# Three by-image attentions of a four-layer network: the out projection by tokens, and the third layer's attention as units with jobs

### Which function is being tuned?

```python
q = (x @ Wq + bq).reshape(B, S, H, key_dim).transpose(0, 2, 1, 3)
k = ((x @ Wk + bk) * scaling).reshape(B, S, H, key_dim).transpose(0, 2, 1, 3)
v = x @ Wv + bv
g = x @ Wg + bg
qr = q * cos + _rotate_every_two(q) * sin
kr = k * cos + _rotate_every_two(k) * sin
vr = v.reshape(B, S, H, head_dim).transpose(0, 2, 1, 3)
qk = jnp.einsum('bhsd,bhtd->bhst', qr, kr) * mask
denom = jnp.clip(jnp.abs(jax.lax.stop_gradient(qk).sum(-1, keepdims=True)), 1.0, None)
qk = qk / denom
out = jnp.einsum('bhst,bhtd->bhsd', qk, vr).transpose(0, 2, 1, 3)
mu = out.mean(-1, keepdims=True)
var = ((out - mu) ** 2).mean(-1, keepdims=True)
out = (out - mu) / jnp.sqrt(var + 1e-05)
out = out.reshape(B, S, H * head_dim)
out = jax.nn.silu(g) * out
return out @ Wo + bo
...
h = h + _L2_attn_ref(_layernorm(h, axis=-1), ...)
h = h + _L2_ffn_ref(_layernorm(h, axis=-1), ...)
```

### What does the change do?

`attention` goes and `retention` comes. In it the 32 units follow each other without a break; between them stand jobs, each with one PSUM bank out of a ring of two: projections of the next chunk (q, k, their swapped forms sq and sk, v, g), the turn back of an image (back) and the out projection of two images (out). ScalarE makes all masked copies of the queries (`widen`), formerly shared by three engines, and copies the sums unit by unit. In all three by-image attentions the out projection now has the tokens as its rows: the weights move with 256 columns, and the product lands token by token, so VectorE adds it to h and takes the statistics in the attention itself (`add_rows`). The out bias is added to all of h at the start of each of these stages. Their boundaries no longer turn back, add or take statistics (`added`). Three bias rows of 256 are added to the rows that are loaded to all partitions; the buffer rows_in of the last stage lies in yT now.

```diff
-def boundary(nc, core, first=None, final=None, kept=None, ahead=(), rows_to=None, made=None, by_place=False):
+def boundary(nc, core, first=None, final=None, kept=None, ahead=(), rows_to=None, made=None, by_place=False, added=False):
...
                 pe.wait_ge(core.consts_in.sem, 32)
-            for i in range(IMAGES if made is None and first is None else 0):
...
                         nc.vector.bn_aggr(core.moments[:, j - 1, :], core.stats[:, j - 1, :])
-            for i in range(IMAGES if made is None else 0):
...
-            dve.wait_ge(core.h_ready.sem, core.h_ready.value(0, IMAGES))
-            nc.vector.bn_stats(core.stats[:, IMAGES - 1, :], h[:, IMAGES - 1, :]).then_inc(core.stats_ready.sem, 1)
-            dve.wait_ge(core.stats_ready.sem, core.stats_ready.value(0, IMAGES))
-            nc.vector.bn_aggr(core.moments[:, IMAGES - 2, :], core.stats[:, IMAGES - 2, :])
-            nc.vector.bn_aggr(core.moments[:, IMAGES - 1, :], core.stats[:, IMAGES - 1, :])
-            dve.drain()
+            if not added:
+                dve.wait_ge(core.h_ready.sem, core.h_ready.value(0, IMAGES))
+                nc.vector.bn_stats(core.stats[:, IMAGES - 1, :], h[:, IMAGES - 1, :]).then_inc(core.stats_ready.sem, 1)
+                dve.wait_ge(core.stats_ready.sem, core.stats_ready.value(0, IMAGES))
+                nc.vector.bn_aggr(core.moments[:, IMAGES - 2, :], core.stats[:, IMAGES - 2, :])
+                nc.vector.bn_aggr(core.moments[:, IMAGES - 1, :], core.stats[:, IMAGES - 1, :])
+                dve.drain()
...
-    if made is None:
+    if made is None and not added:
         core.back_ready.close(IMAGES if first is None else IMAGES // 2)
-    core.h_ready.close(IMAGES)
...
-def attention(nc, core, ctx, layer):
+def retention(nc, core, ctx):
...
+    ring = [4, 7]
+    by_step = {s: [] for s in range(UNITS + 8)}
+    for c in range(CHUNKS):
+        if c + 1 < CHUNKS:
+            for at, found in {0: [("q", 0), ("q", 1)], 1: [("k", 0), ("k", 1)], 2: [("sq", 0), ("sq", 1), ("v", 0)],
+                              3: [("sk", 0), ("sk", 1), ("v", 1)], 4: [("v", 2), ("g", 0)], 6: [("v", 3)],
+                              7: [("g", 1), ("g", 2)], 9: [("g", 3)]}.items():
+                by_step[c * PER + at] += [(name, m, c + 1) for name, m in found]
+        for i in range(G):
+            by_step[c * PER + 2 * i + 6].append(("back", i, c))
+        for half in range(2):
...
+            def claim(job):
+                name, m, c = job
+                if job in place_of:
+                    j, n = place_of[job], len(ring)
+                    if j >= n:
+                        done(pe, S.bank_free[j % n], j // n)
+                    else:
+                        done(pe, S.g_ready, (1, G)[j])
...
+            def turn_back(job):
+                _, i, c = job
+                claim(job)
+                done(pe, gated, G * c + i + 1)
+                for t in range(OK):
+                    last = nc.tensor.transpose(bank(job)[:, t * R:(t + 1) * R], scaled[:, i % 2, t * P:(t + 1) * P], ident[0:R, 0:R])
+                last.then_inc(S.projected.sem, 1)
...
+            def out_rows(job):
+                _, half, c = job
+                claim(job)
+                done(pe, S.o_copied, G * c + 2 * (half + 1))
+                wo = weight(core, "o2", OK)
+                for b in range(2):
+                    i = 2 * half + b
+                    for k in range(OK):
+                        last = nc.tensor.matmul(bank(job)[0:R, b * D:(b + 1) * D], oT[:, k, i * R:(i + 1) * R], wo[:, k, :],
+                                                start=k == 0, stop=k == OK - 1)
+                last.then_inc(S.projected.sem, 1)
...
+            def unit_values(u):
+                c, m, i = u // PER, u % DK, u % PER // DK
+                done(pe, S.weights_ready, u + 1)
+                if u < 2:
+                    done(pe, S.g_ready, u + 2)
+                if u % PER == 0:
+                    done(pe, S.vals_ready, G * (c + 1))
+                if u >= 2:
...
+            for s in range(steps):
+                if s < UNITS:
+                    unit_scores(s)
+                for job in by_step[s]:
+                    makers[job[0]](job)
+                if LAG <= s < UNITS + LAG:
+                    unit_values(s - LAG)
...
+            def add_rows(job):
+                _, half, c = job
+                done(dve, S.projected, number[job] + 1)
+                images = range(4 * c + 2 * half, 4 * c + 2 * half + 2)
+                for b, i in enumerate(images):
+                    nc.vector.tensor_tensor(S.h[:, i, :], bank(job)[0:R, b * D:(b + 1) * D], S.h[:, i, :], ALU.add)
+                dve.drain()
+                let_go(dve, job)
+                for i in images:
+                    nc.vector.bn_stats(S.stats[:, i, :], S.h[:, i, :])
+                dve.drain()
+                for i in images:
...
+            nc.vector.tensor_tensor(S.h[:, :, :], S.h[:, :, :], row(core, "o2", R).unsqueeze(1).broadcast_to([R, IMAGES, D]), ALU.add)
+            for job in head_jobs:
+                if job[0] in takers:
+                    takers[job[0]](job)
+            for s in range(steps):
+                if s < UNITS:
+                    unit_mask(s)
+                if s >= 4 and s % 2 == 0 and s // 2 - 2 < IMAGES:
+                    variance(s // 2 - 2)
+                if s >= 5 and s % 2 == 1 and s // 2 - 2 < IMAGES:
+                    normalise(s // 2 - 2)
+                for job in by_step[s]:
+                    if job[0] in takers:
+                        takers[job[0]](job)
...
+            def widen(c, m):
+                done(act, q_turned, c + 1)
+                if c >= 2:
+                    done(act, S.scored, PER * (c - 1))
+                for j in range(QUAD):
+                    last = nc.scalar.activation(wide[:, c % 2, m, j, :], raw[:, 0, m, :], ACT.Copy, scale=headmask[:, j:j + 1])
+                last.then_inc(q_wide.sem, 1)
...
+            def copy_sums(u):
+                i, m = u // DK, u % DK
+                done(act, S.sums_ready, u + 1)
+                if m == 0 and i >= 2:
+                    done(act, S.norm_ready, i - 1)
+                nc.scalar.activation(raw_sums[:, i % 2, m * HALF:(m + 1) * HALF, :], sums[m][:, :, 0:HV + 1], ACT.Copy)
+                nc.scalar.drain()
+                act.sem_inc(sums_copied.sem, 1)
...
+                nc.gpsimd.tensor_tensor(scaled[:, i % 2], norm[:, i % 2].rearrange("p n d -> p (n d)"), silu[:, i // G % 2, i % G, :],
+                                        ALU.mult).then_inc(gated.sem, 1)
...
@@ -1272,16 +942,16 @@
         next_at = {0: [("lat", 0)], 1: [("q", 0)], 2: [("k", 0)], 3: [("k", 1)], 5: [("q", 1)], 6: [("v", 0)], 7: [("v", 1)]}
     else:
         next_at = {0: [("q", 0), ("q", 1)], 1: [("k", 0), ("k", 1)], 6: [("v", 0)], 7: [("v", 1)]}
+    out_at = (0, 4) if softmax else (0, 7)
     by_step = {}
     for c in range(CHUNKS):
         for at in range(PER):
-            found = []
-            if c >= 1 and at in (4, 5):
-                found.append(("out", at - 4, c - 1))
+            found = [("out", half, c - 1) for half in range(2) if c >= 1 and at == out_at[half]]
             if c + 1 < CHUNKS:
                 found += [(name, m, c + 1) for name, m in next_at.get(at, ())]
             by_step[c * PER + at] = found
-    by_step[UNITS] = [("out", m, CHUNKS - 1) for m in range(DK)]
+    by_step[UNITS - 1].append(("out", 0, CHUNKS - 1))
+    by_step[UNITS] = [("out", 1, CHUNKS - 1)]
     head_jobs = [(name, m, 0) for name, m in inputs]
     loop_jobs = [job for s in range(UNITS + 1) for job in by_step[s]]
     number = {job: j for j, job in enumerate(head_jobs + loop_jobs)}
...
                                                 start=k == 0, stop=k == DK - 1)
+                last.then_inc(S.projected.sem, 1)
+
+            def out_rows(job):
+                _, half, c = job
+                claim(job)
+                done(pe, S.o_copied, PER * c + 4 * (half + 1))
+                for b in range(2):
+                    i = 2 * half + b
+                    for k in range(DK):
+                        last = nc.tensor.matmul(bank(job)[0:R, b * D:(b + 1) * D], oT[:, c % 2, k, i * R:(i + 1) * R],
+                                                weight(core, f"o{layer}", DK)[:, k, :], start=k == 0, stop=k == DK - 1)
                 last.then_inc(S.projected.sem, 1)
 
...
             def fill(step):
                 for job in by_step[step]:
-                    (value_rows if job[0] == "v" else project)(job)
+                    {"v": value_rows, "out": out_rows}.get(job[0], project)(job)
...
@@ -1429,6 +1107,20 @@
                 dve.drain()
                 dve.sem_inc(S.rows_ready.sem, 1)
                 let_go(dve, job)
+
+            def add_rows(job):
+                _, half, c = job
+                done(dve, S.projected, number[job] + 1)
```

(256 more changed lines are left out.)

611 lines of the change are left out of this document (147 added, 464 removed).

### What does the profiler show before the change?

One profiled execution on the slowest core, in us unless ns is written; L12 is line 12 of the kernel. 1 busy time (PEld: TensorE's weight loads), 2 busy tenths in 40 slices (PEclk: granted clock), 3 DMA queues, 4 the chain that ended last, 5 costly groups with the idle time before them and its releaser, 6 DMA issues. The chain is left out here.

```text
span 1531.5 us, 20640 instructions
## 1 busy us (share of the span) xinstructions
PE 1152.3 (75%) x7534; PEld 741.3 (48%) x7534; DVE 855.8 (56%) x1709; ACT 531.7 (35%) x944; POOL 208.7 (14%) x181
## 2 busy tenths in 40 slices
PE   6888764898188669606599889859976878459997
PEld 5444433565144345303345545535543444259996
DVE  4566666264756464784645446451055775747774
ACT  0654322232247543772222323322215430203331
POOL 0000000475100000000012112100000000015662
PEclk9789975799599779857787999969978997559999
DMA  5000018122300000000000000010000000324552
GB/s 187 1 1 1 2 42 343 50 81 60 83 0 2 1 1 0 1 0 0 16 1 1 0 0 0 0 55 22 0 1 0 2 1 1 97 90 141 150 149 50
DMA packets 21834, 62.59 MB, mean 41 GB/s; under 512 B 3816, under 2 KB 14151, under 8 KB 19024
## 3 DMA queue, kind: packets, MB, share of 16 engines
q1 hardware_dynamic: 13248, 44.33, 8.6%
q0 software_dynamic: 7584, 12.99, 3.6%
q10 hardware_dynamic: 912, 4.06, 0.8%
HBM read 50.83 MB, written 11.98 MB: 41 GB/s over the span
## 5 line engine op out<-in xcount | busy, mean ns | idle before, releaser
L3019 PE MATMUL ps<-gate_act,downT 128*128 128x384 f32 x96 | 33.1, 509 | 65.5 <-DVE gate_act L3189 65.5
L1461 DVE RECIPROCAL recip<-ps 128x96 f32<-128x96 f32 x64 | 48.3, 755 | 57.2 <-PE ps L1394 54.6
L342 PE MATMUL ps<-con,xn 96*128 96x96 f32 x192 | 32.6, 370 | 58.5 <-DVE xn L410 58.5
L2909 POOL DMA_INDIRECT rows_in<-rows,row_source x24 | 40.4, 1682 | 261.3 <-DVEq L2246 211.5
L375 DVE TENSOR_TENSOR h<-ps,h 96x256 f32<-96x256 f32 x96 | 37.3, 393 | 67.0 <-PE ps L334 67.0
L2841 ACT ACTIVATE gelu_out<-ps 128x768 f32<-128x768 f32 x32 | 26.1, 815 | 138.0 <-PE ps L257 126.8
L1367 PE MATMUL ps<-wide,stat 64*96 64x384 f32 x256 | 63.8, 579 | 12.6 <-ACT wide L1575 10.0
L699 PEld LDWEIGHTS ps<-vals,weights 96*96 96x96 f32 x512 | 54.5, 189 | 29.3 <-DVEq L925 15.1
L3011 PE MATMUL ps<-xT,yT 128*128 128x384 f32 x192 | 63.9, 496 | 4.5 <-DVE xT L3114 4.5
L2709 POOL DMA_INDIRECT xT<-rows,source x31 | 33.5, 1080 | 241.2 <-DVEq L2675 230.1
L699 PE MATMUL ps<-vals,weights 96*96 96x64 f32 x512 | 58.7, 277 | 7.5 <-DVEq L925 7.4
(11 more groups left out here) (381 smaller groups left out, 2837.5 us busy)
## 6 DMA issues: line engine op xcount, KB each, us to landing
w_raw<-in_moe SPq DMA_DIRECT2D x16, 1024.0 KB, 5.8
expert_raw<-in_moe SPq DMA_DIRECT2D x8, 768.0 KB, 7.7
late_w<-in_att SPq DMA_DIRECT2D x1, 3072.0 KB, 26.2
rows_back<-made SPq DMA_DIRECT2D x8, 384.0 KB, 7.7
raw_w<-in_raw SPq DMA_DIRECT2D x1, 2304.0 KB, 16.9
expert_w<-in_moe SPq DMA_DIRECT2D x1, 2048.0 KB, 7.9
patches<-in_patches ACTq DMA_DIRECT2D x2, 768.0 KB, 8.2
patches<-in_patches SPq DMA_DIRECT2D x2, 768.0 KB, 16.4
```

The source lines that it names most:

```text
L342: last = nc.tensor.transpose(forth[i % RING][:, m, :], xn[:, i % XN, m * P:(m + 1) * P], ident[0:SEQ, 0:SEQ])
L1461: nc.vector.reciprocal(recip[:, :], made[:, 1, :])
L3019: last = nc.tensor.matmul(ps[:, 2 * c + m, 0:CT], downT[:, k, m * P:(m + 1) * P], gate[:, k, c * CT:(c + 1) * CT], start=k == 0, stop=k == ...
```

### How fast was the old version?

| what | us |
|---|---|
| median of 3 runs | 1533.56 (1532.16 to 1534.25) |
| the profiled execution, its own time | 1533.35 |
| its span in the profile | 1531.5 |
| TensorE busy in the span | 1152.3 (75%) |
| VectorE busy | 855.8 (56%) |
| ScalarE busy | 531.7 (35%) |
| GpSimd busy | 208.7 (14%) |

### What was expected?

Each touched stretch was taken to lie on the path that sets the end, with TensorE bounding the third attention. 47 us of tails less 19 of cost plus 17 from TensorE made 45, so 1488 us, 8 times in 10 within 1464 to 1514.

### Did it help?

Change in run time: -3.2%.

The changed kernel takes 1480.09 us (median of 4 runs, 1479.27 to 1488.91) against 1532.86 us: ratio 0.968, 95% interval 0.965 to 0.970, 52.8 us less. The span of the profiled execution is 1478.0 us against 1531.5.

The account below looks back on a forecast made before the run.

Parts of the forecast that it names:

- the three tails: Ends of first, third and fourth attention: serial adds and statistics move between the units, saving 16, 15 and 16, together 47 us.
- TensorE's share: Third attention: units with jobs close 10 of 26 us of gaps, cheaper out matmuls give 7 more, 17 us.
- The adds' new place: Adds, statistics and biases inside the three attentions cost 19 us: 6 first, 6 fourth, 2 third, 5 for biases.
- the bias: Adding the out bias to h at each attention's start, mostly under the first projections, costs 5 us for all three.
- The rival: Third attention's 72 jobs make TensorE wait for mask and eviction, adding 122 us, to 1610; slower was given 0.05.

### Why was the prediction right?

The forecast was 1488 us, between 1464 and 1514; measured were 1480. The direction and the range held, and the mechanism did in part: 45 us were forecast and 53 came, but in another division. That the sum came so near is in part luck: the three tails gave 10 us less than forecast and TensorE's share next to nothing of its 17, while 26 us that stood in no term, the clock and an earlier start in the third attention, took their place.

**The main cause.** The third layer's attention gives 39.8 of the 53.5 us by which the spans differ. Runs divide it in four, one step after another. The length of this attention, from one normalising to the next, is 274.9 us before. It is 257.7 us when, in the old kernel, ScalarE's masked copy is moved ahead of the silu; 250.3 when TensorE's wait at the start for VectorE's zeroing and centring is moved as well, and ScalarE's dropped; 247.0 in the new kernel with the out projection left by features; 235.1 in the changed kernel. So an idle stretch and the low clock behind it are worth 17.2 us, the start wait 7.4, all the rest of the rewriting into units with jobs 3.3, the out projection by tokens 11.9. Two waits that the old kernel could have lost without a rewriting hold 24.6 of these 39.8 us. The times of the whole kernel scatter more: beside the kernel before they gave 17.0 us for the copy, 20.8 for both moves, and 47.0 and 52.8 for the whole change.

**The tails: sized too large.** I took 47 us off for the serial adds behind the three attentions. The rows of the traces give 13.7 in the third, 12.9 in the first (21.84 to 8.97) and 10.8 in the fourth (19.58 to 8.77), together 37.4. Behind the third's last gated image 8.8 us remained, not 7, and behind the last scaling of the first and the fourth 5.8 and 5.6 us up to the finished statistics, not 4. Two more things were left out of the sum. The load of the square root's table, 1.28 us, lay under the adds and now stands in the way at the end of the first and the fourth attention. And I gave the fourth the first one's tail, while its adds began 5.83 us behind the last scaling and not 8.34.

**The adds' new place: about right, and the bias free.** I charged 19 us for adds, statistics and biases between the units. In the first attention the stretch of the units grew by 4.8 us and in the fourth by 6.4, where 6 and 6 were charged; this is one trace against one, of attentions that scatter by some 3 us. In the third the kernel with the product by features is 1.7 us shorter there, close to the 2 charged, but that difference holds the matmuls too. The 5 us for adding the out bias to h did not show: it takes 4.42 us of VectorE, and the way to the first unit is as long as before in the first and the fourth attention (-0.1 us each).

**The step that failed: TensorE's share in the third attention.** I said that the units with jobs would close 10 us of gaps and that the out matmuls, with 256 columns in place of 384, would be a third cheaper, 7 us more. The second part is wrong in sign. The profile has 128 of them, not 64, since the weights now move once for every image and chunk of features: 32768 columns instead of 24576, and 32.9 us busy instead of 29.6. The first part was about right in size (8 us) and came to nothing in the sum. With the masked copy moved, so that the clock is at its upper level, the old kernel's units take 188.87 us, 168.15 of them with TensorE busy, hence 20.7 idle; the changed kernel's take 188.55, 176.26 busy and 12.3 idle. The 8 us of closed gaps paid for 8 us more of matmuls.

**What I did not see.** Nearly all of the 16.1 us by which the third attention's units became shorter is the clock: 204.6 us before, 188.9 with the masked copy moved and nothing else changed, 188.6 in the changed kernel. The trace before showed it. The stretch from which I counted TensorE's gaps began at 795 us, though this attention starts at 750, and I read its mean clock of 0.87 as one number. In the old kernel ScalarE did its part of the masked copies behind the gates' silu, TensorE sat idle for 2.43 us, and then the granted clock was at 1.2 GHz from 792 to 826 us; the projections of the next chunk had begun at 822.4. A second trace with the same code shows the same. With the copy first, the idle time is 0.99 us, the clock 1.00 in these units, and the kernel 17 us faster. The gap put back into the changed kernel, 3.82 us long, also brings the clock down, but for less than 3.9 us: there projections stand between the units. So the change guards against the loss in two ways, by leaving no gap there and by what comes behind it.

I also missed the start, 10.1 us. The old kernel held the first projection for VectorE's zeroing and centring, which only the value projections need. Of the 10.1 us the moved copy brought 1.5, and moving that wait, with ScalarE's own dropped, 6.6 more (and 0.8 behind the start). The other 2.0 us were not taken apart.

**The rival.** That the jobs of the third attention, with two banks in one order, would make TensorE wait 1.7 us each and take the time to 1610 us did not come: TensorE's idle time in the units is 12.3 us for 72 jobs.

### What carries over to other kernels?

Read the granted clock of the stretch that you mean to change in slices, and look at what the engine did just before it fell: an idle gap of 2.4 us cost 17 us here, and moving one copy ahead of an activation brought them back. Before counting what a rewriting brings, ask which of its parts the old kernel could have by moving a wait; here two moves hold 25 of the 40 us of one attention. When the moving and the stationary operand change places, count instructions times columns, not columns alone.

### What did the runs show of the hardware?

In the kernel before, an idle gap of 2.43 us was followed by a low clock that lasted far longer than the gap. TensorE was busy for all of the 20 us from 800 to 820, and the clock stayed at half (windows of 10 us; the columns are those of the first such row above):

```profile
800.00:810.00 10.00, 10.00 (x45) 6.38 (x45) 4.66 (x11) 2.79 (x6) 2.21 (x3) 0.50 0.00 1
810.00:820.00 10.00, 10.00 (x51) 7.40 (x50) 5.10 (x13) 2.54 (x6) 1.26 (x1) 0.50 0.01 2
```

The same units without the gap before them ran at 1.00 (788 to 810 us, with the copy moved), and with projections among them the clock was back within 3.9 us, even behind a gap of 3.82. The Trainium skill, "TensorE: Matmul & The Clock Gate", section "What's actually happening", says that the throttled state is the default and that activity releases it, and knows two levels, 1.2 and 2.4 GHz. The trace agrees on the levels (0.50 and 1.00). That activity releases the throttle it bears out for the projections, and not for these units: an engine shown as busy without a break did not get its clock back. What in the units holds it down no run here shows.
